# Two layer norms without a shift term, first norm by halves, a four-step gate guard, more idle matmuls and new job times in an eight-core adaLN block

## The chip, the cores and the metric

The kernel runs on all 8 cores of one Trainium2 chip. Each core works on half of the queries of one of four batch items and needs nothing from the other cores. The metric is the device time in microseconds (us) of the slowest core; lower is better. Times inside one execution are read from a profile and counted from that core's first instruction.

## What is computed

The reference, cut to what matters (4 batch items, 512 tokens, hidden width 256):

```python
mod = (silu(c) @ wmod)                      # six rows of 256 per batch item: sa, ca, ga, sb, cb, gb
ga = (2 * (ga >= 0) - 1) * maximum(abs(ga), 0.25)      # the gate guard, gb alike
h = layernorm(x) * (1 + ca) + sa
q, k, v = h @ Wq.T, h @ Wk.T, h @ Wv.T      # 16 query heads, 4 key/value heads of 128
attn = softmax(causal(q @ k.T))             # float32, no scaling
x = x + ga * (attn @ v @ Wo.T + bo)
h = layernorm(x) * (1 + cb) + sb
gate, up = h @ lut[gate_idx].T, h @ lut[up_idx].T      # 688 wide, weights out of a table of 16
x = x + gb * ((silu(gate) * up) @ lut[down_idx].T)
```

## The kernel before

Every core reads its 512 tokens (`xt`, 4 tiles of 128), normalises all of them, turns them into `h1T` on TensorE (jobs `h1`), and splits `h1T` and the weights into a high and a low float16 part so that Q, K, V and the scores come from three float16 products each (`split_product`, L540). The weights arrive in six chunks of 512 KB (`CHUNKS`: k, q of group 0, v, q of groups 1 to 3). Job `W n` makes the high part of chunk n (`w_hi`), job `Wlo n` the low part (`w_lo`).

Attention goes in 8 steps s: four groups of heads for the second tile of own queries (s = 0 to 3), then four for the first tile (s = 4 to 7). In a step, job `S` makes a score tile (PE L540, then the row maximum on VectorE L894, then the exponential on ScalarE L730); job `R` takes the reciprocal of the four row sums on VectorE (L902) and scales the four tiles on GpSimd (L997); `T` turns them on TensorE (L628) and ScalarE copies the result (L684); `PV` multiplies by the values (L640); `E` is ScalarE's copy of the result; `O` is the output projection (L648) with VectorE's sum behind it (L921). After `O` of step 3 and again of step 7, VectorE multiplies by the gate (L928), adds x (L931) and takes the statistics of the second layer norm; `h2` finishes the norm and turns it (L654), `gu` makes gate and up (L665), `dn` the down projection (L676), whose result VectorE gates and adds (L957, L959).

Beside all this the table weights are built: for each of three pieces VectorE makes four bit masks (L847), ScalarE (L707) and GpSimd (L1012) make eight interpolated arrays (`pair`), and VectorE merges them with seven predicated copies (`merge`, L865). The gate piece is n = 0, up 1, down 2.

Every engine runs its instructions in the order of one list. `schedule()` sorts jobs by a number computed from the table `WHEN`; each engine then walks the sorted list and issues its share of each job. So a changed number moves a job on all engines at once, and no engine looks past an instruction that waits. Four PSUM banks `gen` are used in turn: a job that writes one waits until the job four places ahead of it in that turn has been read out (`released`).

GpSimd does the power -1/2 of both norms (`root`, L980) and then minus mean times that (L982). `warm(n)` issues n matmuls of the identity by itself into a PSUM bank that nobody reads: 12 at the start (`WARM`), 6 behind the turned x (`WARM_MID`). `guard_gates` holds the two gate rows away from zero (L405 to L413), on VectorE.

## Time and profile before

| | us |
|---|---|
| three runs | 138.33, 148.87, 149.6 |
| their median | 148.87 |
| the profiled execution | 138.47 |
| its span, slowest core (core 2) | 136.7 |
| spans of the eight cores | 133.1 to 136.7 |

The profiled execution stands beside the 138.33 run; its time is 1.8 us more than the span of its slowest core, which is what lies around the program. Busy shares of that core: TensorE matmul 83%, VectorE 71%, ScalarE 56%, GpSimd 44%. The rows from the trace stand in a section of their own below; columns of the timeline are start, length, engine, line, operation, out<-in, count, and in brackets the idle time ahead with what ended it. One fp32 matmul of the program shows as two records, one fp16 matmul and one transpose as one.

### The profile page before, as it was taken

How to read it: one execution, taken by the hardware profiler on the slowest of the kernel's cores; microseconds unless marked ns; L12 is line 12 of the kernel's file. 1: busy time of each engine (PE TensorE's matmuls, PEld its weight loads, DVE VectorE, ACT ScalarE, POOL GpSimd, SP SyncE). 2: the span in 40 equal slices, each digit the busy share in tenths (PEclk: the TensorE clock that was granted, in tenths of full speed). 3: DMA queues.
4: the chain of work that ended last, by engine and by line, in shares of the span. 5: the costliest groups of instructions: out<-in, count | busy, mean ns of one | idle time of the engine just before them, and what ended most of it. 6: DMA issues, size and time to landing. Idle time of an engine off the chain costs nothing.

```text
span 136.7 us, 2001 instructions; the slowest of 8 cores (133.1 to 136.7 us)
## 1 busy us (share of the span) xinstructions
PE 113.2 (83%) x640; PEld 83.8 (61%) x640; DVE 96.3 (71%) x191; ACT 77.1 (56%) x152; POOL 60.7 (44%) x65
## 2 busy tenths in 40 slices
PE   5745299999979999998999999939720799997990
PEld 5645194864755668765768666728510479975970
DVE  0511992897993868888968879999989089662432
ACT  3000555569965769999999499694520741132210
POOL 3030418979604078649499524393599000020000
PEclk9965558999968999999999999999996589999999
DMA  3699999995410000000000000000000000001001
GB/s 95 193 296 303 341 348 190 184 249 191 45 19 0 5 0 2 0 0 0 0 5 2 0 0 7 0 0 0 0 0 0 0 2 0 5 0 38 0 0 38
DMA packets 3466, 8.74 MB, mean 64 GB/s; under 512 B 640, under 2 KB 1536, under 8 KB 3328
## 3 DMA queue, kind: packets, MB, share of 16 engines
q1 hardware_dynamic: 3024, 8.07, 18.2%
q0 software_dynamic: 432, 0.55, 5.0%
q8 instruction: 5, 0.08, 0.2%
q14 instruction: 5, 0.04, 0.1%
HBM read 10.00 MB, written 0.26 MB: 75 GB/s over the span
## 4 chain that ended last, share of the span: by engine, by line
PE 64%; DVE 10%; DMA 8%; issue 6%; POOL 5%; ACT 3%; SPq 2%; DVEq 0%; ACTq 0%; POOLq 0%
PE gen L540 24%; PE ot L640 12%; PE gen L665 8%; DMA stage<-wq_r 8%; PE pt L628 5%; PE gen L676 4%; PE gen L648 4%; PE gen L576 3%; DVE slot L865 3%; PE ot L547 2%; PE gen L583 2%; POOL rstd L980 2%; POOL prob L997 1%; DVE up_w L865 1%; POOL slot L1012 1%
## 5 line engine op out<-in xcount | busy, mean ns | idle before, releaser
L997 POOL TENSOR_SCALAR prob<-prob,rinv 128x512 f32<-128x512 f32 (+3 forms) x32 | 26.8, 856 | 20.3 <-DVE rinv L902 20.3
L865 DVE COPY_PREDICATED slot<-bits,slot 128x1376 f32<-128x1376 uint8 (+1 forms) x12 | 22.1, 1841 | 4.2 <-issue 4.0
L640 PE MATMUL ot<-stage,vS 128*128 128x512 f32 (+1 forms) x48 | 22.4, 569 | 2.2 <-ACT stage L684 2.2
L894 DVE CUSTOM_DVE_ANT_0 prob<-gen,mask 128x512 f32<-128x512 f32 (+3 forms) x32 | 15.2, 483 | 9.0 <-PE gen L540 8.0
L730 ACT ACTIVATE prob<-prob,nmax 128x512 f32<-128x512 f32 (+3 forms) x32 | 17.8, 557 | 4.6 <-DVE nmax L894 4.6
L707 ACT ACTIVATE slot<-bits,lutb,lutd 128x1376 f32<-128x1376 uint8 (+1 forms) x12 | 18.9, 1574 | 1.6 <-DVE down_w L865 1.6
L540 PE MATMUL gen<-kT,qT 128*128 128x512 f16 (+3 forms) x96 | 18.1, 299 | 0.0
L1012 POOL TENSOR_SCALAR slot<-bits,lutd,lutb 128x1376 f32<-128x1376 uint8 (+1 forms) x9 | 14.0, 1561 | 8.1 <-issue 7.8
L628 PEld LDWEIGHTS pt<-ident,prob 128*128 128x128 f32 x80 | 9.7, 141 | 8.6 <-POOL prob L997 3.9
L628 PE MATMUL pt<-ident,prob 128*128 128x128 f32 x80 | 12.3, 274 | 3.0 <-POOL prob L997 2.5
L648 PE MATMUL gen<-wo,stage 128*128 128x256 f32 x64 | 14.6, 379 | 0.0
L684 ACT ACTIVATE stage<-pt 128x512 f32<-128x512 f32 (+1 forms) x24 | 12.1, 514 | 3.1 <-PE pt L628 3.1
L540 PEld LDWEIGHTS gen<-kT,qT 128*128 128x128 f16 x96 | 9.1, 99 | 6.1 <-issue 2.8
L980 POOL TENSOR_TENSOR rstd<-mv,mhalf 128x1 f32<-128x1 f32 (+1 forms) x3 | 3.7, 1238 | 20.2 <-DVE mv L796 20.2
L648 PEld LDWEIGHTS gen<-wo,stage 128*128 128x128 f32 x64 | 11.8, 190 | 1.4
L640 PEld LDWEIGHTS ot<-stage,vS 128*128 128x128 f32 x48 | 8.7, 208 | 5.9 <-issue 2.7
L540 PE MATMUL gen<-h1T,wq 128*128 128x256 f16 x96 | 11.5, 273 | 0.0
L540 PEld LDWEIGHTS gen<-h1T,wq 128*128 128x128 f16 x96 | 9.4, 98 | 1.8
L770 ACT ACTIVATE act_t<-gen 128x256 f32<-128x256 f32 (+2 forms) x8 | 2.4, 326 | 12.6 <-PE gen L665 12.6
L547 PE MATMUL ot<-ident 128*128 128x128 f32 x36 | 7.1, 382 | 1.5 <-POOL ident L965 1.5
L665 PE MATMUL gen<-h2T,gate_w 128*128 128x128 f32 (+1 forms) x48 | 7.4, 278 | 1.0 <-ACT h2T L760 1.0
L547 PEld LDWEIGHTS ot<-ident 128*128 128x128 f32 x36 | 6.9, 294 | 1.5 <-POOL ident L965 1.5
(95 smaller groups left out, 190.0 us busy)
## 6 DMA issues: line engine op xcount, KB each, us to landing
stage<-wq_r SPq DMA_DIRECT2D x4, 512.0 KB, 11.3
wo<-wo_r SPq DMA_DIRECT2D x4, 512.0 KB, 19.2
early<-wm SPq DMA_DIRECT2D x1, 1024.0 KB, 13.1
early<-xk SPq DMA_DIRECT2D x2, 256.0 KB, 3.5
prob<-wm SPq DMA_DIRECT2D x1, 512.0 KB, 6.6
stage<-wk_r SPq DMA_DIRECT2D x1, 512.0 KB, 7.6
stage<-wv_r SPq DMA_DIRECT2D x1, 512.0 KB, 10.9
x<-xq SPq DMA_DIRECT2D x1, 256.0 KB, 12.9
```

Source lines behind the costliest of these rows:

```text
L540: mm = pe.matmul(dst, w(a), m(c), start=(n == 0 and k == 0), stop=(n == len(pairs) - 1 and k == 2))
L547: pe.matmul(ot_ps[0][:, 0:P], ident[:, :], ident[:, :], start=True, stop=True)
L628: mm = pe.transpose(pt_ps[n % 2][:, (m - first) * P:(m - first + 1) * P], prob[:, s % PRING, m, j * P:(j + 1) * P], ident[:, :])
L640: pe.matmul(ot_ps[s % 2][:, first * P:NR * P], vS[:, j, group_of(s), :], pT[:, n % PTRING, 0:(NR - first) * P], start=(j == order[0]), sto ...
L648: mm = pe.matmul(dst[:, 0:HID], oT[:, s % 2, h, :], wo[:, g * NR + h, :], start=(h == 0), stop=(h == NR - 1))
L665: mm = pe.matmul(dst[0:rows, (2 * k + u) * P:(2 * k + u + 1) * P], ffn_w[name][:, c, f * P:f * P + rows], h2T[:, c, :], start=(c == 0), st ...
L707: act.activation(slot_of(n, k), bit_of(n, 0), ACT.Identity, bias=lutb[:, 2 * k:2 * k + 1], scale=lutd[:, k:k + 1]).then_inc(pair_act, 1)
L730: act.activation(p, p, ACT.Exp, bias=nmax[:, s % PRING, m:m + 1], scale=-1.0, accum_out=rsum[:, s % PRING, m:m + 1]).then_inc(sc_exp, 1)
L865: dve.copy_predicated(slot_of(n, x), bit_of(n, b), slot_of(n, y)).then_inc(merged, 1)
L894: dve.tensor_tensor_reduce(out=prob[:, s % PRING, m, 0:keys], in0=bank[:, 0:keys], in1=mask[:, S - keys:S], scale=-1.0, scalar=-NEG, op0=A ...
L997: pool.tensor_scalar(p, p, rinv[:, s % PRING, m:m + 1], 0.0, ALU.mult, ALU.add).then_inc(p_norm, 1)
L1012: pool.tensor_scalar(slot_of(n, k), bit_of(n, 0), lutd[:, k:k + 1], lutb[:, 2 * k:2 * k + 1], ALU.mult, ALU.add).then_inc(pair_pool, 1)
```

## The change

- First layer norm: statistics, root and normalisation run in two halves of two tiles each, ahead of the job list. VectorE alone normalises, with mean and inverse deviation as the two scalars of one instruction (`normalise`, L785 after); the product minus mean times deviation on GpSimd, the sign change of the mean on VectorE and ScalarE's part of the normalisation are gone. TensorE turns each half as it comes (jobs `x`), with 6 idle matmuls behind each half and the modulation job `mod 0` between them.
- Second layer norm: GpSimd does one step (a job `root` of its own), VectorE normalises in job `h2`.
- Gate guard: four VectorE steps (two of them independent) in place of five.
- `WARM` is 26 in place of 12.
- The high part of chunk 0 (k) moves from VectorE to ScalarE, behind ScalarE's part of `h1`; VectorE keeps chunk 1.
- GpSimd's mask step is a job, and every number in `WHEN` is new, which moves jobs on all engines. GpSimd and PE now wait for `R` jobs by their place in the list, since step 7's `R` comes ahead of step 6's.

```diff
-WARM = 12
+WARM = 26
-W_ON_DVE = 2
+W_ON_DVE = (1,)
...
-    "norm4": 0.85, "norm5": 0.57, "norm6": 5.37, "norm7": 6.45,
+    "norm4": 3.63, "norm5": 0.96, "norm6": 7.69, "norm7": 3.09,
...
+            low_side = act_t[:, :, :, :].rearrange("p a b n -> p (a b n)")
+            gate = grow[:, :, :].rearrange("p a n -> p (a n)")
+            below = xn2[:, :].bitcast(I16)
+            dve.wait_ge(row_copy, 1)
+            dve.tensor_scalar(low_side, gate, -GUARD, None, ALU.min).then_inc(row_step, 1)
+            dve.tensor_scalar(below, gate, 0.0, None, ALU.is_lt).then_inc(row_step, 1)
+            dve.wait_ge(row_step, 2)
+            dve.tensor_scalar(gate, gate, GUARD, None, ALU.max).then_inc(row_step, 1)
+            dve.wait_ge(row_step, 3)
+            dve.copy_predicated(gate, below, low_side).then_inc(row_step, 1)
...
+                elif kind == "x":
+                    half = job[1]
+                    for t in range(half * NT // 2, (half + 1) * NT // 2):
+                        pe.wait_ge(ln_xn[0], t + 1)
+                        for c in range(NC):
+                            mm = pe.transpose(gen[BANK[("h1", c)]][:, t * P:(t + 1) * P], xt[:, t, c * P:(c + 1) * P], ident[:, :])
+                            if t == NT - 1:
+                                mm.then_inc(h1_mm, 1)
+                    warm(WARM_MID)
...
-                    pe.wait_ge(p_norm, NR * (s + 1))
+                    pe.wait_ge(p_norm, NR * nth("R", s))
...
+            def normalise(which, i, dst, src, n):
+                dve.wait_ge(ln_rstd[which], n)
+                dve.tensor_scalar(dst, src, mv[which][:, i, 0:1], rstd[which][:, i:i + 1],
+                                  ALU.subtract, ALU.mult).then_inc(ln_xn[which], 1)
...
-                pool.wait_ge(ln_eps[which], 2 * n)
+                pool.wait_ge(ln_eps[which], n)
                 pool.tensor_tensor(rstd[which][:, i], mv[which][:, i, 1], mhalf[:, i], ALU.pow).then_inc(ln_rstd[which], 1)
-                pool.wait_ge(ln_rstd[which], n)
-                pool.tensor_tensor(nmr[which][:, i], mv[which][:, i, 0], rstd[which][:, i], ALU.mult).then_inc(ln_nmr[which], 1)
```

ScalarE at the start of the program, before (wk, wq, wv are the high parts of weight chunks, early is x and the fp32 h1):

```order
L693 ACTIVATE cth<-cin 128x2 [waits c_in]
L684 ACTIVATE wv<-stage 128x1024 [waits chunk_in2]
L689 ACTIVATE early<-early,nmr1,rstd1 128x256 [waits ln1_nmr] x2
L714 ACTIVATE h1T<-gen2,modT 128x512 [waits mod_out,h1_mm]
L714 ACTIVATE early<-gen2,modT 128x512
L684 ACTIVATE wq<-stage 128x1024 [waits chunk_in3]
L684 ACTIVATE wq<-stage 128x1024 [waits chunk_in5]
```

and after:

```order
L684 ACTIVATE cth<-cin 128x2 [waits c_in]
L702 ACTIVATE h1T<-gen2,modT 128x512 [waits mod_out,h1_mm]
L702 ACTIVATE early<-gen2,modT 128x512
L681 ACTIVATE wk<-stage 128x1024 [waits chunk_in0]
L681 ACTIVATE wq<-stage 128x1024 [waits chunk_in3]
L681 ACTIVATE wv<-stage 128x1024 [waits chunk_in2]
L681 ACTIVATE kT<-gen3 128x512 [waits k_mm]
```

The value chunk no longer stands ahead of x, and the key chunk has come in behind `h1`.

TensorE behind the output projections of steps 1 and 2, before (pt is a `T` job, ot a `PV` job, of step 5 first and then of step 6; gen0 to gen2 are `O` of steps 3 to 5):

```order
L648 MATMUL gen3<-wo,stage 128x256 x3
L640 MATMUL ot1<-stage,vS 128x512 [waits ot_out,v_out,pt_act]
L640 MATMUL ot1<-stage,vS 128x256 [waits v_out,pt_act]
L628 MATMUL pt0<-ident,prob 128x128 [waits pt_act,p_norm]
L628 MATMUL pt0<-ident,prob 128x128 x3
L628 MATMUL pt1<-ident,prob 128x128 [waits pt_act,p_norm]
L628 MATMUL pt1<-ident,prob 128x128
L648 MATMUL gen0<-wo,stage 128x256 [waits wo_in3,ot_out,sc_max]
```

and after:

```order
L645 MATMUL gen3<-wo,stage 128x256 x3
L637 MATMUL ot1<-stage,vS 128x512 [waits ot_out,v_out,pt_act]
L625 MATMUL pt0<-ident,prob 128x128 [waits pt_act,p_norm]
L625 MATMUL pt0<-ident,prob 128x128 x3
L637 MATMUL ot1<-stage,vS 128x256 [waits v_out,pt_act]
L625 MATMUL pt1<-ident,prob 128x128 [waits pt_act,p_norm]
L625 MATMUL pt1<-ident,prob 128x128
L645 MATMUL gen0<-wo,stage 128x256 [waits wo_in3,ot_out,sc_max]
```

The last `PV` of step 5 now stands behind the first `T` of step 6, and that `T` waits for a semaphore that also counts step 7's four tiles.

VectorE around the result of the first down projection (outb), before:

```order
L796 TENSOR_SCALAR mv2<-mv2 128x1
L946 SCALAR_TENSOR_TENSOR act_t<-act_t,gen0 128x128 [waits gu_tanh]
...
L957 TENSOR_TENSOR outb<-gen1,grow 128x256 [waits dn_mm]
L959 TENSOR_TENSOR outb<-outb,x1 128x256 [waits dn_gate]
L946 SCALAR_TENSOR_TENSOR act_t<-act_t,gen3 128x256 [waits gu_tanh,dn_mm]
```

and after:

```order
L780 TENSOR_SCALAR mv2<-mv2 128x1 [waits ln2_mv]
L952 TENSOR_TENSOR outb<-gen1,grow 128x256 [waits dn_mm]
L954 TENSOR_TENSOR outb<-outb,x1 128x256 [waits dn_gate]
L785 TENSOR_SCALAR xn2<-x1,mv2,rstd2 128x256 [waits ln2_rstd,h2_mm]
L941 SCALAR_TENSOR_TENSOR act_t<-act_t,gen3 128x256 [waits gu_tanh,dn_mm]
```

The normalisation of the last tile (xn2), ScalarE's work before, stands behind two instructions that wait for the down projection of the other tile.

## Rows read from the trace of the kernel before

**Rows 1.** The page, part 2: granted TensorE clock in 40 slices of 3.42 us.

```profile
PEclk9965558999968999999999999999996589999999
```

**Rows 2.** The chain that ended last, in order of time, 13 to 44 us.

```profile
13.80 0.70 DVE wq L827
...
14.53 1.23 DVE wq L781
...
18.52 2.56 PE ot L547 x12
...
36.52 1.34 DVE gate_w L865
...
38.71 3.66 PE gen L576 x8
```

**Rows 3.** Timeline, the start and the first two steps.

```profile
1.52 4.38 PE L547 MATMUL ot<-ident 128*128 128x128 f32 x24 [1.52 <-POOL ident L965]
...
15.10 1.06 ACT L684 ACTIVATE wv<-stage 128x1024 f16<-128x1024 f32 x1 [10.75 <-DMA stage<-wv_r]
...
18.56 0.78 ACT L714 ACTIVATE h1T<-gen,modT 128x512 f16<-128x512 f32 x1 [1.42 <-PE gen L583]
...
20.87 3.14 PE L540 MATMUL gen<-h1T,wk 128*128 128x512 f16 x12
...
23.84 4.09 PE L540 MATMUL gen<-h1T,wq 128*128 128x256 f16 x36
...
35.26 1.84 PE L566 MATMUL gen<-csl,early 128*128 128x1 f32 x16
...
45.95 0.65 PE L540 MATMUL gen<-kT,qT 128*128 128x384 f16 x3
```

**Rows 4.** Windows of 34 to 44 us: core 0, then core 2.

```profile
core 0: us, PE busy (x) PEld busy (x) DVE busy (x) ACT busy (x) POOL busy (x), PEclk, DMA share, GB/s
34.00:44.00 10.00, 10.00 (x65) 7.08 (x66) 8.23 (x19) 9.13 (x21) 4.20 (x3) 1.00 0.24 22
...
34.00:44.00 10.00, 9.06 (x45) 6.16 (x43) 8.19 (x14) 7.56 (x13) 3.83 (x4) 0.83 0.23 22
```

**Rows 5.** The page, part 5: ScalarE's interpolated arrays.

```profile
L707 ACT ACTIVATE slot<-bits,lutb,lutd 128x1376 f32<-128x1376 uint8 (+1 forms) x12 | 18.9, 1574 | 1.6 <-DVE down_w L865 1.6
```

**Rows 6.** Timeline, 77 to 112 us.

```profile
77.57 1.72 POOL L997 TENSOR_SCALAR prob<-prob,rinv 128x256 f32<-128x256 f32 x4 [1.70 <-DVE rinv L902]
...
87.79 4.05 POOL L997 TENSOR_SCALAR prob<-prob,rinv 128x256 f32<-128x256 f32 x4 [4.36 <-DVE rinv L902]
...
88.01 1.69 DVE L865 COPY_PREDICATED up_w<-bits,slot 128x1376 f32<-128x1376 uint8 x1
...
92.15 1.99 DVE L413 TENSOR_TENSOR grow<-grow,act_t 128x512 f32<-128x512 f32 x1
...
92.98 5.34 PE L648 MATMUL gen<-wo,stage 128*128 128x256 f32 x24
...
98.79 0.42 DVE L921 TENSOR_TENSOR acc<-gen,acc 128x256 f32<-128x256 f32 x1
...
101.05 0.14 DVE L796 TENSOR_SCALAR mv<-mv 128x1 f32<-128x1 f32 x1
...
102.36 2.13 POOL L980 TENSOR_TENSOR rstd<-mv,mhalf 128x1 f32<-128x1 f32 x1
...
104.57 1.28 POOL L982 TENSOR_TENSOR nmr<-mv,rstd 128x1 f32<-128x1 f32 x1
...
111.33 0.61 PE L665 MATMUL gen<-h2T,gate_w 128*128 128x128 f32 x4
```

**Rows 7.** Timeline, 120 to 125 us: the turn from one query tile to the other.

```profile
120.35 3.07 PE L676 MATMUL gen<-down_w,hidT 128*128 128x256 f32 x12
...
120.98 0.55 POOL L980 TENSOR_TENSOR rstd<-mv,mhalf 128x1 f32<-128x1 f32 x1 [15.13 <-DVE mv L796]
...
123.34 0.44 PE L654 MATMUL gen<-ident,xn 128*128 128x128 f32 x2
...
124.77 0.68 PE L665 MATMUL gen<-h2T,gate_w 128*128 128x128 f32 x4 [0.99 <-ACT h2T L760]
```

More of the change, by code:

```diff
@@ L176, in schedule @@
     at = {}
-    for n, job in enumerate([("norm1",), ("mod", 0), ("h1", 0), ("h1", 1)]):
-        at[job] = PROLOGUE - 1 + 0.1 * n
+    for n, job in enumerate([("x", 0), ("mod", 0), ("x", 1), ("h1", 0), ("h1", 1)]):
+        at[job] = PROLOGUE - 8 + 0.1 * n
     for n in range(3):
@@ L197, in schedule @@
         at[("idx", n)] = PROLOGUE + when[f"i{n}"]
+    at[("mask",)] = PROLOGUE + when["mask"]
     at[("rows",)] = when["rows"]
@@ L214, in schedule @@
     at[("h2", 1)] = at[("O", NG - 1)] + when["second"]
+    for i in range(QT):
+        at[("root", i)] = at[("O", NG * (QT - i) - 1)] + when["root"]
     for n in range(FT // 2):
@@ L329, in block_program @@
         mask = sb("mask", [P, S], F32)
+        place = sb("place", [P, P + 1], F32)
         mhalf = sb("mhalf", [P, NT], F32)
[L331 removed]
         key_at, query_at = place[:, 0:P], place[:, P:P + 1]
@@ L651, in _ @@
                 elif kind == "h2":
-                    pe.wait_ge(ln2_xn, nth(*job))
+                    pe.wait_ge(ln_xn[1], nth(*job))
                     for c in range(NC):
@@ L696, in _ @@
                 bank = gen[BANK[job]] if kind in IN_GEN else None
-                if kind == "norm1":
-                    for i in range(1, NT, 2):
-                        normalise(0, i, 1, ln_xn_act)
-                if kind == "W" and job[1] >= W_ON_DVE:
+                if kind == "W" and job[1] not in W_ON_DVE:
                     n = job[1]
@@ L815, in _ @@
                 bank = gen[BANK[job]] if kind in IN_GEN else None
-                if kind == "norm1":
-                    dve.wait_ge(ln_nmr[0], 1)
-                    for i in range(0, NT, 2):
-                        dve.tensor_scalar(xt[:, i, :], xt[:, i, :], rstd[0][:, i:i + 1], nmr[0][:, i:i + 1],
-                                          ALU.mult, ALU.add).then_inc(ln_xn_dve, 1)
-                    pairs = lutb[:, :].rearrange("p (k two) -> p k two", two=2)
-                    dve.wait_ge(lut_in, 16)
-                    dve.tensor_tensor(lutd[:, :], pairs[:, :, 1], pairs[:, :, 0], ALU.subtract).then_inc(lut_diff, 1)
-                elif kind == "W" and job[1] < W_ON_DVE:
+                if kind == "W" and job[1] in W_ON_DVE:
                     n = job[1]
@@ L839, in _ @@
                     n, b = job[1:]
+                    if n == 0 and b == 0:
+                        pairs = lutb[:, :].rearrange("p (k two) -> p k two", two=2)
+                        dve.wait_ge(lut_in, 16)
+                        dve.tensor_tensor(lutd[:, :], pairs[:, :, 1], pairs[:, :, 0], ALU.subtract).then_inc(lut_diff, 1)
                     dve.wait_ge(idx_in[n], 16)
@@ L934, in _ @@
                         aggregate(1, i, n + 1)
-                        variance(1, slice(i, i + 1), n + 1)
+                        spread(1, slice(i, i + 1), n + 1)
+                elif kind == "h2":
+                    i, n = job[1], nth(*job)
+                    if n > 1:
+                        dve.wait_ge(h2_mm, n - 1)
+                    normalise(1, i, xn2[:, :], x1[:, i, :], n)
                 elif kind == "gu":
@@ L977, in root @@
             def root(which, i, n):
-                pool.wait_ge(ln_eps[which], 2 * n)
+                pool.wait_ge(ln_eps[which], n)
                 pool.tensor_tensor(rstd[which][:, i], mv[which][:, i, 1], mhalf[:, i], ALU.pow).then_inc(ln_rstd[which], 1)
-                pool.wait_ge(ln_rstd[which], n)
-                pool.tensor_tensor(nmr[which][:, i], mv[which][:, i, 0], rstd[which][:, i], ALU.mult).then_inc(ln_nmr[which], 1)
-            root(0, slice(0, NT), 1)
-            pool.wait_ge(pos_in, 16)
-            pool.wait_ge(mask_0, 1)
-            pool.tensor_scalar(mask[:, S - P:S], key_at, query_at, NEG,
-                               ALU.is_gt, ALU.mult).then_inc(mask_set, 1)
+            for half in range(2):
+                root(0, slice(half * NT // 2, (half + 1) * NT // 2), half + 1)
             for job in SCHEDULE:
@@ L1001, in _ @@
                     load_indices(n)
+                elif kind == "root":
+                    root(1, slice(job[1], job[1] + 1), nth(*job))
                 elif kind == "Wlo" and job[1] >= WLO_ON_POOL:
@@ L1013, in _ @@
                                        ALU.mult, ALU.add).then_inc(pair_pool, 1)
-                elif kind == "gates" and GATES_ENGINE == "p":
-                    guard_gates(pool)
-                elif kind == "h2":
-                    i = job[1]
-                    root(1, slice(i, i + 1), nth(*job))
 def by_partition(a, tiles=None):
```

116 lines of the change are left out of this document (45 added, 71 removed), and 6 rows, old and new, of the table WHEN.

## Prediction

> **What bounds the kernel now.** I read the page first: TensorE is the busiest engine, and its granted clock falls from full (2.4 GHz) to half (1.2 GHz) in three places: slices 3 to 6 (7 to 20 us), slice 11 (38 to 41 us) and slices 30 to 32 (103 to 110 us) [rows 1]. Then the chain that ended last. Up to 20.9 us it is a weight chunk's DMA, two VectorE steps on that chunk, and idle matmuls that stand ahead of the first product [rows 2]. From there to 84 us it is TensorE's own products, but for one place: at 36.5 us a predicated copy of VectorE holds back a row maximum, TensorE stands still, and the gate rows' product takes 3.66 us [rows 2]. From 84 to 106 us TensorE has run out of work: VectorE's copies, GpSimd's scaling and root, and ScalarE's normalisation are the chain [rows 6]. From 106.7 us it is TensorE again, with a pause between the two query tiles [rows 7]. So I price the start, the place at 38 us, and the stretch from 84 us on; between 45 and 84 us TensorE has the same products before and after and hides the rest.
>
> The sum is made against the profiled execution, 138.47 us (span 136.7 and 1.8 around it). The median of the three runs is 148.87, but 138.33 is one of the three; I forecast the time of an execution like the profiled one, and 2% of it (2.8 us) is about what a measurement of this kernel can tell from no change.
>
> **The start.** Before, x is normalised only behind the split of chunk 1, at 15.8 us, because VectorE's list has chunk 1 first: 0.70 and 1.23 us from 13.80 on [rows 2]. After, VectorE normalises by halves before the list; x is there by about 10 us. But TensorE is not: 12 idle matmuls took 4.38 us from 1.52 [rows 3], 0.365 each, so 26 take 9.5 and end at 11.0. Behind them 4 transposes (0.4), 6 idle matmuls (2.2), `mod 0` (1.84 at full clock, as its twin at 35.26 [rows 3]) and 4 transposes (0.4) end at 15.9, and the last 6 idle ones at 18.1. The same sum says that TensorE never rests, so I take the full clock. ScalarE's two steps on `h1` (0.78 each) and then the key chunk (1.06, the price of the value chunk [rows 3]) start at 16.0 and end at 18.6: the first K product starts there, against 20.87 [rows 3], a gain of 2.2. Part of it goes back: VectorE now has both halves of `h1` low (1.3), the low part of chunk 0 (1.2), and both parts of chunk 1 (1.9 [rows 2]) in a row from 17.5, so Q 0 starts at 22.1 against 23.84 [rows 3]. **Gain 1.7.** Bounds: 0 if the two `h1` steps and the chunk each come a little later than the idle matmuls let them, 2.9 if the key chunk is not late.
>
> **The place at 38 us.** `S 1 0` now stands ahead of `mod 1`, and `rows` four jobs later. Before, core 2 was idle there for about 0.9 us and at clock 0.83 over 34 to 44 us; core 0 had neither, with TensorE busy 10.00 of 10.00 us at clock 1.00 [rows 4]. The gate product's 3.66 us [rows 2] is twice what half the clock would leave of it, so up to 0.9 + 1.8 = 2.7 us are to be had. I do not take them all, because ScalarE becomes the bound: between the first row maximum (29.4) and the copy of the second V product it has three arrays at 1.57 [rows 5], six exponentials, three copies out of PSUM and one weight chunk (1.06 [rows 3]), 13.9 us, so that copy ends at 43.3 and `S 1 3`, which waits for its bank, starts there; before it started at 45.95 [rows 3]. 45.95 - 43.3 = 2.6 in all, **0.9 more than the start gave**. If the clock falls here too (`mod 1`'s one-column products lie next to a wait in both kernels) this term is -0.2; if ScalarE's exponentials are shorter than the 0.9 that I count, it is 1.8.
>
> **From 84 us.** I keep before's times here and subtract the 2.6 at the end. The guard took VectorE 4.4 us, from the end of the copy at 89.7 to 94.14 [rows 6], of which its last step 1.99 [rows 6]; four steps at the 0.6 that the other four average are 2.4, so VectorE has 2.0 less to do. That gain hides, since the next thing is late. `R 7` now runs ahead of `R 6` on GpSimd, and `T 6` waits for both. `R 6` ran 87.79 to 91.84 [rows 6]; after, both start at about 90.0, behind the exponentials of step 7, and take two times 1.72 (`R 5`'s four tiles at 77.57) to two times 4.05 [rows 6]. I take 6.6, near the slow end, since VectorE's predicated copies fill this stretch: `T 6` at 96.6 against 92.3.
> GpSimd's root, the same instruction, took 2.13 us beside one of those copies and 0.55 us beside small steps [rows 6, 7]. The Trainium skill, GPSIMD Engine Reference, section 1 (Specifications), says that GpSimd shares its SBUF interfaces with VectorE and contends with instructions that have two SBUF inputs or run in a two-port mode; the trace agrees. Taken at its word it puts both sets at two times 4.05, `T 6` at 98.1 and the time 1.5 us higher than my sum.
> Behind `T 6` stand the last `PV 5` and then three `O` of 5.34 us [rows 6]. TensorE has done under 1 us of work since 88.7, so I expect half the clock on the first of it: `O 3` ends at 101.4, `O 5` at 105.0 (before 98.3). VectorE's sums and statistics of `O 3` took 2.4 us from 98.79 to 101.19 [rows 6]; after, they end at 103.8. Then comes what the change removes: before, the root (2.13, beside a copy), the product (1.28 [rows 6]) and ScalarE's 0.6 led to 106.6; after, the root costs 0.55 [rows 7], hidden behind `O 5`, and the normalisation is 0.45 on VectorE behind the sum of `O 5`, 106.0. Turning it, `T 7` and four `PV` stand between that and `gu 1 0`, 4.2 us with the clock full again; so `gu 1 0` starts at 110.2, against 111.33 [rows 6]. **Gain 1.1**; bounds 4.0 (`T 6` at 93.4, full clock) and -1.5 (two times 4.05, and one tile held by the next copy).
> The second of the two norms loses. Its root still costs 0.55 at 120.98 [rows 7], off the path, and its normalisation used to be ready when the down projection ended, so that TensorE turned it at 123.34 and went on at 124.77, 4.42 us after `dn 1` began [rows 7]. Now it stands behind VectorE's two steps on `outb`, which wait for `dn 1`: 3.07 + 0.15, two steps of 0.42, the normalisation 0.42, turning 0.45 and ScalarE's copy 0.5 with their hand-overs make 5.9. **Loss 1.5**, certain by the order; 3.3 if the clock drops in the longer pause.
>
> A rule that speaks for the change: the Trainium skill, VectorE: DVE Perf Modes, section on the perf-mode tier table, has a float32 tensor_scalar from SBUF do two elements in the time in which tensor_tensor does one, so the guard would gain beyond one step less. By it the guard would be 0.2 to 0.3 us cheaper still; the sum does not use it.
>
> Sum: 138.47 - 1.7 - 0.9 - 1.1 + 1.5 = 136.3 us. **136.3.**
>
> **Rivals.**
> 1. **GpSimd's two sets are short** (or TensorE keeps its clock through the pause). For it: `R 5` took 1.72 us [rows 6]. Against it: the nearest set, in this very stretch, took 4.05 [rows 6]. Then `gu 1 0` gains 3.5 in place of 1.1, and with ScalarE's stretch at 1.2: 133.5 us. Chance 0.28.
> 2. **The order costs the front of the program**, or the idle matmuls do not hold the clock: if it falls over `mod 0` and its neighbours, as it did beside `mod 1`, the first K products run at half the clock, 1.3 us, or the gate product does, 1.8: 137.9 us. Chance 0.17.
> 3. **Slower: `T 6` behind `R 7`.** TensorE had 8.4 us of slack between `O 5` (98.3) and the turning of h2 (106.7). If `R 6` ends at 98.5, the queue behind it (`PV 5`, three `O` at half clock, the sum, the normalisation) reaches 108.5 in place of 106.6, `gu 1 0` loses 1.5 in place of gaining 1.1, the pause between the tiles costs 2.5, and the front gives 1.7: 138.47 - 1.7 + 1.5 + 2.5 = 140.8 us. It decides from `R 6` ending later than about 97.5 on before's clock. For it: GpSimd's first tile of a set waited out a whole copy each time. Against it: it needs three waits at once. Chance 0.10.
> 4. **The new norm does nothing for the time**: the first is hidden by the idle matmuls, the second by `O 5`, and the job times only move waits: within 1 us of before, inside rival 2's number.
> 5. My forecast, 136.3: chance 0.45.
>
> **How the numbers follow.** The forecast's own bounds are 135 to 137.7, by the terms above. Rival 1 lies at 132 to 135, rival 2 at 137 to 139, rival 3 at 139.5 to 141. Leaving out the outer tenth on each side: 132.6 to 139.6. Faster by over 2% means under 135.7: all of rival 1 and a quarter of the forecast, 0.40. Slower by over 2% means over 141.2: a third of rival 3 and mishaps that I don't name, 0.06. Within 2%: 0.54.
>
> **What the profile after would show.** Start: the idle matmuls end at 11.0, clock 1.00 until 30 us, first K product at 18.6, Q 0 at 22.1. At 38 us: no half clock; `S 1 3` at 43.3. At 84 us before's picture 2.6 us earlier. Then `T 6` some 4 us later than before relative to step 7's scores, `O 3` at half clock, `h2`'s turning just behind `O 5`; and between `dn 1`'s end and the second `gu` 2.8 us in place of 1.35. The prediction is wrong if the shift at 84 us is below 1 or above 4, if `T 6` isn't held, or if the clock falls where I have it full.

## The result, and the profile after

The changed kernel is slower: 142.82 us in the profiled execution and 143.2 as the median of its undisturbed ones, against 138.35 for the kernel before; the ratio is 1.035 with a 95% interval of 1.023 to 1.048. The forecast was 136.3 with a range up to 139.6. Some executions of both kernels have a core pair at a lower clock and take 145 to 154 us; they are left out, and the others are called undisturbed.

The profiled execution adds up against the one before: spans 136.7 and 141.0 us, 4.3 more, and the slowest core of each is at the same point when its last score product starts, 84.23 and 84.15 us. So all 4.3 us come behind it.

The page, part 2, granted TensorE clock in 40 slices of 3.5 us, answers [rows 1]:

```profile
PEclk9999999999658999999999999955569999997799
```

The start is at the full clock (2.4 GHz) up to 35 us. Half clock (1.2 GHz) comes at 36 to 43, at 91 to 104, and again near 130 us.

The start, timeline of core 5 (the slowest), TensorE, start and length in us, answers [rows 3]:

```profile
1.52 8.05 PE L542 MATMUL ot<-ident 128*128 128x128 f32 x52 [1.52 <-POOL ident L960]
...
11.18 1.84 PE L561 MATMUL gen<-csl,prob 128*128 128x1 f32 x16
...
20.17 2.78 PE L535 MATMUL gen<-h1T,wq 128*128 128x256 f16 x24 [0.77 <-DVE wq L765]
...
35.10 2.34 PE L561 MATMUL gen<-csl,early 128*128 128x1 f32 x16 [1.27 <-issue]
...
45.69 0.49 PE L535 MATMUL gen<-kT,qT 128*128 128x384 f16 x2
```

The idle matmuls are shorter than I had them (0.31 us each), and Q 0 is 3.7 us ahead of the core in [rows 3]. But `mod 1` waits for its load (issued at 16.40, 18.6 us under way), and `S 1 3` is at 45.69, where it was. The half clock at 36 to 43 us is not on every core: cores 5, 6 and 7 have it and need 54.2 to 56.5 us from `S 0 0` to the last score product; cores 0 to 4 do not and need 52.1 to 52.3.

The same stretch on core 0, GpSimd, VectorE and TensorE:

```profile
16.46 1.04 PE L535 MATMUL gen<-h1T,wk 128*128 128x512 f16 x4 [1.15 <-ACT wk L681]
...
17.62 1.19 POOL L1002 TENSOR_SCALAR stage<-stage 128x1024 f32<-128x1024 f32 x1 [0.34 <-ACT wq L681]
17.82 1.53 DVE L813 TENSOR_SCALAR wq<-stage 128x1024 f16<-128x1024 f32 x1
...
18.89 2.43 POOL L1004 TENSOR_TENSOR wq<-stage,wq 128x1024 f16<-128x1024 f32 x1
19.38 3.02 DVE L765 SCALAR_TENSOR_TENSOR wq<-stage,wq 128x1024 f16<-128x1024 f32 x1
...
22.55 4.20 PE L535 MATMUL gen<-h1T,wq 128*128 128x256 f16 x24 [2.69 <-DVE wq L765]
```

On cores 0 to 3 VectorE's two steps on the first Q weights stand beside GpSimd's two on the fourth chunk and take 1.53 and 3.02 us; in [rows 2] they took 0.70 and 1.23. TensorE waits 2.69 us and then runs Q 0 at a clock of 0.61 (24 to 28 us). From Q 0 to `S 0 0` it takes 8.2 us on these cores for the 6.54 of the kernel before. On the other four it takes 7.5, with a pause of 0.8 us for VectorE's low part of the keys: 3.14 us of VectorE's work on the value chunk stands ahead of that.

Windows of core 5: the stretch and its length in us, then busy us and instructions of PE, PEld, DVE, ACT, POOL, granted clock, DMA share, GB/s; answers [rows 4], and the stretches behind:

```profile
36.00:40.00 4.00, 4.00 (x17) 2.32 (x17) 2.52 (x4) 3.39 (x8) 2.28 (x2) 0.55 0.04 12
40.00:44.00 4.00, 4.00 (x14) 2.56 (x12) 1.70 (x6) 2.12 (x5) 2.02 (x2) 0.59 0.00 0
...
92.00:96.00 4.00, 1.95 (x2) 0.37 (x2) 3.93 (x8) 1.65 (x2) 4.00 (x5) 0.50 0.00 0
96.00:100.00 4.00, 0.92 (x5) 0.92 (x6) 1.65 (x1) 0.00 (x0) 4.00 (x5) 0.50 0.00 0
100.00:104.00 4.00, 4.00 (x12) 3.17 (x12) 0.00 (x0) 2.53 (x3) 0.63 (x1) 0.50 0.00 0
...
128.00:132.00 4.00, 4.00 (x24) 4.00 (x23) 0.84 (x2) 0.39 (x1) 0.00 (x0) 0.57 0.00 0
```

Timeline of core 5 from 87 us, answers [rows 6]:

```profile
87.97 3.27 POOL L1009 TENSOR_SCALAR slot<-bits,lutd,lutb 128x1536 f32<-128x1536 uint8 x1 [1.98 <-issue]
...
91.23 7.80 POOL L987 TENSOR_SCALAR prob<-prob,rinv 128x256 f32<-128x256 f32 x8
...
93.49 0.40 DVE L406 TENSOR_SCALAR act_t<-grow 128x512 f32<-128x512 f32 x1
...
94.81 0.77 DVE L411 COPY_PREDICATED grow<-xn,act_t 128x512 f32<-128x512 int16 x1
...
99.08 1.12 PE L625 MATMUL pt<-ident,prob 128*128 128x128 f32 x4 [5.13 <-POOL prob L987]
...
101.27 7.04 PE L645 MATMUL gen<-wo,stage 128*128 128x256 f32 x24
...
107.26 0.57 POOL L975 TENSOR_TENSOR rstd<-mv,mhalf 128x1 f32<-128x1 f32 x1 [6.63 <-DVE mv L780]
...
109.24 0.41 PE L651 MATMUL gen<-ident,xn 128*128 128x128 f32 x2 [0.93 <-DVE xn L785]
...
112.72 0.49 PE L662 MATMUL gen<-h2T,gate_w 128*128 128x128 f32 x3
```

GpSimd's lookup (3.27) and the eight scalings of R 7 and R 6 (7.80) stand in one row, and `T 6` starts when they end. The guard is 2.0 us long (93.49 to 95.5), the root 0.57 and the normalisation 0.41. The removed work is gone, but what is late is `T 6`, not this chain.

The chain that ended last, behind `dn 1`, answers [rows 7]: start us, us, what.

```profile
122.00 2.80 PE gen L673 x12
...
125.63 0.42 DVE xn L785
...
126.18 0.42 PE gen L651 x2
...
127.58 7.33 PE gen L662 x48
```

Two output steps, the normalisation and two hand-overs now stand between `dn 1` and the turning; `gu 0` follows 5.74 us behind `dn 1`'s start (121.84 in the timeline) where it was 4.42, and its products take 7.33 us because the clock halved.

### The profile page after: what moved, and what is told of

Read it like the earlier page. It is cut to its first block and busy times, and to the rows that moved or that the text cites. A ratio compares the mean times of both kernels' runs of the same rounds, so it can differ in the third digit from the quotient of the medians.

```text
span 141.0 us, 2075 instructions; the slowest of 8 cores (136.0 to 141.0 us)
## 1 busy us (share of the span) xinstructions
PE 119.6 (85%) x680; PEld 88.2 (63%) x680; DVE 96.7 (69%) x191; ACT 75.9 (54%) x149; POOL 63.0 (45%) x63
## 5 line engine op out<-in xcount | busy, mean ns | idle before, releaser
L987 POOL TENSOR_SCALAR prob<-prob,rinv 128x512 f32<-128x512 f32 (+3 forms) x32 | 29.7, 944 | 14.2 <-DVE rinv L892 14.2
L637 PE MATMUL ot<-stage,vS 128*128 128x512 f32 (+1 forms) x48 | 22.5, 562 | 3.1 <-ACT stage L681 3.1
L855 DVE COPY_PREDICATED slot<-bits,slot 128x1376 f32<-128x1376 uint8 (+1 forms) x12 | 21.5, 1794 | 0.3 <-issue 0.2
L535 PE MATMUL gen<-kT,qT 128*128 128x512 f16 (+3 forms) x96 | 19.3, 313 | 0.3 <-DVE kT L765 0.3
L1009 POOL TENSOR_SCALAR slot<-bits,lutd,lutb 128x1376 f32<-128x1376 uint8 (+1 forms) x9 | 15.5, 1727 | 6.3 <-issue 6.2
L625 PE MATMUL pt<-ident,prob 128*128 128x128 f32 x80 | 13.2, 286 | 5.7 <-POOL prob L987 5.1
L645 PE MATMUL gen<-wo,stage 128*128 128x256 f32 x64 | 16.4, 412 | 0.0
L975 POOL TENSOR_TENSOR rstd<-mv,mhalf 128x2 f32<-128x2 f32 (+1 forms) x4 | 2.6, 638 | 28.7 <-DVE mv L780 28.7
L645 PEld LDWEIGHTS gen<-wo,stage 128*128 128x128 f32 x64 | 13.1, 211 | 2.1 <-issue 0.2
L542 PE MATMUL ot<-ident 128*128 128x128 f32 x76 | 11.1, 313 | 1.5 <-POOL ident L960 1.5
L542 PEld LDWEIGHTS ot<-ident 128*128 128x128 f32 x76 | 10.7, 228 | 1.5 <-POOL ident L960 1.5
L662 PE MATMUL gen<-h2T,gate_w 128*128 128x128 f32 (+1 forms) x48 | 8.3, 302 | 1.0 <-ACT h2T L744 1.0
## 6 DMA issues: line engine op xcount, KB each, us to landing
early<-wm SPq DMA_DIRECT2D x1, 1024.0 KB, 18.6
```

Of the source, the lines that this page charges most:

```text
L535: mm = pe.matmul(dst, w(a), m(c), start=(n == 0 and k == 0), stop=(n == len(pairs) - 1 and k == 2))
L542: pe.matmul(ot_ps[0][:, 0:P], ident[:, :], ident[:, :], start=True, stop=True)
L625: mm = pe.transpose(pt_ps[n % 2][:, (m - first) * P:(m - first + 1) * P], prob[:, s % PRING, m, j * P:(j + 1) * P], ident[:, :])
L637: pe.matmul(ot_ps[s % 2][:, first * P:NR * P], vS[:, j, group_of(s), :], pT[:, n % PTRING, 0:(NR - first) * P], start=(j == order[0]), sto ...
L645: mm = pe.matmul(dst[:, 0:HID], oT[:, s % 2, h, :], wo[:, g * NR + h, :], start=(h == 0), stop=(h == NR - 1))
L662: mm = pe.matmul(dst[0:rows, (2 * k + u) * P:(2 * k + u + 1) * P], ffn_w[name][:, c, f * P:f * P + rows], h2T[:, c, :], start=(c == 0), st ...
```

## The experiments

Each kernel was read in the same way, from its profiled execution: on all eight cores the start of TensorE's first product of K, Q 0, `S 0 0`, of the last score product, `T 6`, `gu 1 0`, `dn 1`, and the end of its work. The table has medians of the eight cores, in us; "time" is the median of the undisturbed executions (one alone for e2, e4, e11, e13 and e15). Behind the bar stand four stages: from the last score product to `T 6`, from the last score product to `gu 1 0`, from there to `dn 1`, and from `dn 1` to the end.

```
kernel                time    K    Q 0  S 0 0  last S | T6-lastS gu-lastS dn-gu end-dn
before               138.35  19.6  22.6  29.1   82.9  |   8.09    27.2    9.02  13.19
after                143.2   16.4  21.5  29.3   82.9  |  14.94    27.9    9.12  16.13
e1 R6 then R7        142.5   16.2  22.0  30.0   83.0  |  11.70    25.2   10.03* 17.1*
e2 R6 early          138.0   16.2  22.3  29.8   83.2  |   9.69    23.5   10.03* 17.6*
e3 norm first        143.4   16.4  22.4  29.4   82.9  |  14.94    28.5*  10.03* 15.60*
e4 old job times     141.6   17.3  23.8  30.6   82.8  |   8.09    24.1    9.88* 18.0*
e5 norm first, warm  141.2   16.4  22.5  30.0   83.5  |  14.94    28.0    9.12  13.96
e6 = e2 and e5       136.2   16.0  22.0  29.5   84.4  |   9.70    22.7    9.12  13.96
e7 Q weights first   142.8   16.1  19.4  26.6   82.3  |  14.95    27.9    9.12  16.14
e8 before, R7 first  139.4   19.1  21.7  28.6   82.4  |  14.91    27.8    9.02  13.50
e9 wm1 first         141.8   15.9  22.0  30.0   82.8  |  14.95    28.1    9.12  16.13
e10 = e6, e7, e9     134.1   16.2  19.4  26.1   79.2  |   9.69    22.8    9.12  13.96
e11 12 idle          144.5   13.6  17.1  26.4   82.5  |  14.94    28.4    9.12  16.14
e13 = e10, 12 idle   135.0   13.9  17.1  26.3   79.2  |   9.70    23.4   10.03* 15.1*
e14 after again      147.1   15.8  21.0  28.9   83.2  |  14.92    28.8*  10.95* 18.0*
e15 = e7 and e9      145.2   16.3  19.5  27.0   81.3  |  14.94    28.3   10.03* 17.1*
e16 = e15, 12 idle   143.0   13.5  16.8  25.7   78.3  |  14.92    28.1   10.03* 17.1*
e17 = e10 again      133.8   16.2  19.4  26.5   80.5  |   9.69    22.6    9.12  13.96
e18 = e13 again      132.5   13.7  16.9  25.7   78.3  |   9.69    22.7    9.12  13.96
```

The kernels ran on five chips: e1 to e4, e5 to e8, e9 to e12, e13 to e16, e17 and e18. Ratios to the kernel before are given on the chips of e5 to e8 (where it took 139.7) and of e17 and e18 (138.84). A star marks medians that are moved by cores whose granted clock stood at 0.81 in the last third of the program; the profiled executions of e2 and e16 are such, at 141.2 and 142.2 us. Without it `T6-lastS`, `dn-gu` and `end-dn` repeat to 0.05 us from chip to chip; `gu-lastS` does not, for kernels alike in this stage it is 27.9 to 28.4. So I read the stages. Times of different chips differ by more than some of the effects here, and where two are set side by side the stage behind them is the evidence. On the chip of e5 to e8 the clock also stood at 0.81 on some cores between 25 and 48 us, which lengthens the way to the last score product there.

**e1 and e2: the order of R 6 and R 7.**

```diff
-    "norm4": 3.63, "norm5": 0.96, "norm6": 7.69, "norm7": 3.09,
+    "norm4": 3.63, "norm5": 0.96, "norm6": 6.40, "norm7": 3.09,   # e1
+    "norm4": 3.63, "norm5": 0.96, "norm6": 5.20, "norm7": 3.09,   # e2
```

> The changed kernel with the two GpSimd sets R 7 and R 6 in the other order (norm6 6.40 for 7.69). Theory GpSimd: TensorE's turning T 6 started at 99.08 us because it waits for eight scalings, of which the last four belong to R 7's neighbour; with R 6 first it waits for four (3.9 us less), so T 6 starts near 95.2, gu 1 0 near 110 instead of 112.7, and the time falls by 2 to 3.5 us, to about 140.5. Theory tail: what costs is behind dn 1 (the normalising step behind the output steps, and the clock falling there), the pause before O 3 being hidden as before: within 0.7 us of the changed kernel. Theory start: the loss stands already at 50 us on half the cores: no change either.

> The changed kernel with R 6 ahead of both the reciprocal of R 7 and the GpSimd lookup step (norm6 5.20). Theory GpSimd: R 6 starts at about 87 instead of 91.2 and ends near 91, T 6 starts near 92, TensorE's pause of 5 to 6 us before it goes nearly away, its clock stays at 1.00 there, and the time falls by 3 to 5 us, to about 139.5, level with the kernel before or 1 us above. If the lookup steps moved behind it hold O 6 or gu 1 0 in its place, the fall is under 2 us. Theory tail and theory start: no change over 0.7 us.

The swap alone brings `T 6` 3.2 us nearer to the last score product and `gu 1 0` 2.7. The time is only 0.7 lower, on another chip, and less than expected: four of its cores had the clock at 0.81 and spans near 140, the others 133.7 to 137.5. With R 6 ahead of the lookup too, `T 6` is 5.2 nearer and `gu 1 0` 4.4 (5.2 in e6, at full clock), and the one execution without the lower clock took 138.0 us, with a median core's span of 134.8 us for 139.4. So the place of these two sets is worth some 5 us in the changed kernel.

**e8: the same place in the kernel before.**

```diff
+for job in (("R", 6), ("R", 7)):
+    SCHEDULE.remove(job)
+    SCHEDULE.insert(SCHEDULE.index(("merge", 1, 6)) + 1, job)
```

The waits for `R` count by the place in the list here too, as in the changed kernel.

> The kernel before with nothing changed but the place of two GpSimd sets: R 7 and then R 6 behind the lookup step, as the changed kernel has them. Theory GpSimd: T 6 starts 15 us behind the last score product instead of 8.1, TensorE's clock is at 0.50 when it starts, and the stretch from the last score product to gu 1 0 grows from 27.3 us by 0.5 to 1.5 us (the pause before the second normalisation shrinks, since R 7 is early), the time by as much. If instead the two sets in a row cost nothing net, it stays within 0.5 us, and the changed kernel's loss is the tail alone.

`T 6` is held exactly as in the changed kernel (14.91), and yet `gu 1 0` comes only 0.6 later and the ratio to the kernel before is 0.999 (0.991 to 1.007). Timeline of e8, core 5:

```profile
88.54 8.01 POOL L1000 TENSOR_SCALAR prob<-prob,rinv 128x256 f32<-128x256 f32 x8
...
96.60 1.54 PE L631 MATMUL pt<-ident,prob 128*128 128x128 f32 x6 [6.65 <-POOL prob L1000]
...
106.89 0.41 PE L657 MATMUL gen<-ident,xn 128*128 128x128 f32 x2 [1.38 <-ACT xn L692]
```

And the kernel before, core 2:

```profile
106.69 0.66 PE L654 MATMUL gen<-ident,xn 128*128 128x128 f32 x2 [4.97 <-ACT xn L689]
```

The kernel before had slack there: its second norm was the later of two waits, and TensorE paused 4.97 us in front of that turning, 1.38 in e8. The change takes that wait away and then spends what it won on `T 6`.

**e4: the changed code with the old job times.**

> The changed kernel's code with the job times of the kernel before (the two keys that it lacks set to 1.96 and 1.61, so that root stands where h2 stood). If the loss comes from the new times (the order R 7, R 6 above all), this one is at 136 to 139.5, at or below the kernel before (138.35); the gain over before is what the norms, the halves and the guard are worth alone. If it comes from the code (normalising on VectorE behind the output steps, weights on ScalarE and VectorE), it stays at 142 to 144.

`T 6` is back at 8.09, and `gu 1 0` stands 24.1 us behind the last score product against 27.2: the code alone is worth 3.1 us in this stage. The new job times cost 3.8 there, more than all of it. What e4 wins it loses in the tail: with the old times too, the turning behind `dn 1` waits 1.39 us for VectorE and the next products 0.99, and the clock falls (18.0, with 0.81 around it). Its time, 141.6, lies above the 136 to 139.5 that I expected if the times were all of the loss.

**e3 and e5: the tail.** e3 puts VectorE's normalisation of the second tile ahead of the output steps; e5 adds three idle matmuls behind `dn 1` and three behind the turning.

```diff
-            for job in SCHEDULE:
+            ahead = [job for job in SCHEDULE if job != ("h2", 0)]
+            ahead.insert(ahead.index(("dn", 1)), ("h2", 0))
+            for job in ahead:                     # VectorE's list
...
                     mm.then_inc(h2_mm, 1)
+                    if nth(*job) > 1:
+                        warm(3)                   # e5
...
                     mm.then_inc(dn_mm, 1)
+                    if nth(*job) == 1:
+                        warm(TAIL)                # e5, TAIL = 3
```

> The changed kernel with VectorE normalising the second row tile ahead of the output steps of dn 1 instead of behind them. Theory tail: dn 1's start to gu 0 0 falls from 5.74 to about 4.6 us, and with a shorter pause the clock does not fall at 128 us, so the time falls by 1.1 (clock falls all the same) to 3 us (it does not), to 140.6 to 142.5. Theory GpSimd: only the 1.1 us or less. Theory start: nothing over 0.7 us.

> The changed kernel with VectorE normalising the second row tile ahead of the output steps, and three idle matmuls behind dn 1 and three behind the turning that follows. Theory clock (the pauses of 0.84 and 0.99 us between dn 1 and gu 0 0 halve the clock for the next 3.4 us, about 1.7 us of time; normalising first alone left it halved): with the pauses filled the granted clock stays at 1.00, and dn 1 to the end of TensorE's work falls from 15.6 us (normalising first alone) to 13.5 to 13.9. Rival (the clock falls for another reason, or the idle matmuls delay the turning by as much): 15 us or more. Time against the changed kernel: 2 to 2.5 us less by the first, under 1 us by the second.

Normalising first gives 0.5 us (16.13 to 15.60), not the 1.1 that I expected, because the root now ends 3.1 us behind `dn 1`'s start, 1.2 before (0.8 us of pause remain): the new times put `O 7` right ahead of `dn 1`. The clock halves all the same on three of the four cores that had it full ahead of this place. Timeline of e3, core 2, then windows of the same:

```profile
121.28 0.41 DVE L785 TENSOR_SCALAR xn<-x,mv,rstd 128x256 f32<-128x256 f32 x1 [0.76 <-POOL rstd L977]
...
123.24 1.11 PE L662 MATMUL gen<-h2T,gate_w 128*128 128x128 f32 x4 [0.99 <-ACT h2T L744]
```

```profile
124.00:128.00 4.00, 4.00 (x26) 4.00 (x26) 0.55 (x2) 0.39 (x1) 0.00 (x0) 0.66 0.00 0
```

The fourth, core 3, has the same two pauses and keeps its clock; its tail is 13.97:

```profile
124.27 0.41 PE L651 MATMUL gen<-ident,xn 128*128 128x128 f32 x2 [0.85 <-DVE xn L785]
125.67 0.68 PE L662 MATMUL gen<-h2T,gate_w 128*128 128x128 f32 x4 [0.99 <-ACT h2T L744]
```

The other four cores were at 0.81, paused 0.3 us ahead of the turning and 0.99 behind it, and did not fall further (15.61). So the pauses can halve the clock and need not; what decides is open. Timeline of e5, core 2:

```profile
125.27 0.94 PE L543 MATMUL ot<-ident 128*128 128x128 f32 x6
...
126.19 0.41 PE L652 MATMUL gen<-ident,xn 128*128 128x128 f32 x2
...
127.58 0.68 PE L665 MATMUL gen<-h2T,gate_w 128*128 128x128 f32 x4 [0.32 <-ACT h2T L749]
```

A gate product of four records takes 1.11 us in e3 and 0.68 in e5. With the pauses filled the stage is 13.96 on every core, 2.2 less than in the changed kernel and as long as on core 3 of e3: the idle matmuls take no time of their own there, they keep the clock.

**e6: both ends.**

> The two repairs together: R 6 ahead of the reciprocal of R 7 and the GpSimd lookup step, the normalising step first, the idle matmuls in the tail. If the loss is made up of the GpSimd sets (4.5 us) and the tail (2.5 us) and of nothing else, the undisturbed cores have spans of 131 to 133 us and the time is 135 to 136, below the kernel before (138.35). If shorter pauses are paid back by a clock of 0.81 from 104 us on (seen on some cores of the runs with R 6 first), the slowest core stays at 138 to 139 and the time at 140 to 141.

The time is 136.2 us, ratio 0.975 (0.961 to 0.989) to the kernel before on the same chip. The two repairs account for the whole loss and more.

**e7, e9, e15: the start.** e7 makes the high part of the first Q weights on ScalarE, e9 issues the 1 MB load of `wm1` ahead of the four of `wo`, e15 does both.

```diff
-W_ON_DVE = (1,)                                # e7
+W_ON_DVE = ()
...
+SCHEDULE.remove(("W", 1))                      # e7
+SCHEDULE.insert(SCHEDULE.index(("W", 3)), ("W", 1))
...
-            for g in range(NG):                # e9: the loop over wo, from here
...
             load_wm(1)
+            for g in range(NG):                # to here
```

> The changed kernel with the high part of the first Q weights made by ScalarE right behind that of the K weights, instead of by VectorE behind the low part of K's. Theory weights (the first K product came 3.3 us earlier but Q 0 only 1.1 and S 0 0 not at all, because VectorE's 1.5 + 3.0 us on these weights stand side by side with GpSimd's work on the fourth block): Q 0 starts near 20 on all cores instead of 22.5 on half of them, and S 0 0 near 28. Whether the time falls tells if the start matters at all: 1 to 2 us less if the S stage is bound by its start, nothing if by VectorE and ScalarE behind it.

> The changed kernel with the 1 MB load of wm1 issued ahead of the four loads of wo instead of behind them. Theory load: cores whose S 0 0 comes at 27.5 (three of the eight) lose their 2 to 3 us at mod 1, which waits for a load that lands at 35 to 36.5, and the clock is halved for the next 6 us there; with the load 2 MB nearer to the front it lands before 32, mod 1 and rows run at full clock, and S 0 0 to the last score product takes 52.2 us on every core instead of 52 to 56.5. The time falls by 0.5 to 1.5 us. Rival (the stretch is bound by VectorE and ScalarE): 53 to 56 us as before and no change of the time.

> The changed kernel with the two repairs of the start alone (the high part of the first Q weights on ScalarE first, the load of wm1 ahead of wo). If it was the two together that kept the start's gain from the last score product: last score product near 79 to 80 us on most cores for 82.6, time 1.5 to 3 us below the changed kernel's on the same chip. If the gain needs nothing of this and came in the kernel with all repairs from elsewhere: under 1 us.

e7 brings `S 0 0` 2.7 us forward, and the last score product 0.6: the stretch between grows from 52.3 to 55.9. Six of its cores stood at 0.81 for part of the time between 25 and 38 us, so part of that growth may not be e7's own; of the two that never did, one takes 52.1 and one 55.9. e9 alone does nothing to the medians. Together (e15) the last score product comes 1.9 us earlier than in e14, the changed kernel on the same chip. The time is 1.9 less too (145.2 for 147.1), but all cores of e14 ended at 0.81 and four of e15, so it proves little. The 1.9 is less than the 3 us that I expected at the last score product, and cores spread from 79.2 to 83.2. Each of seven cores pauses 1.2 to 1.8 us at about 31 to 33 us; on four of them the clock then halves for the next 3 to 7 us, on cores 3, 4 and 7 (1.2 to 1.3 us) it does not. In e9, core 2, `mod 1` no longer waits for the load, but the product ahead of it for VectorE (1.16 us), and the clock was 0.50 at 38 to 42 us all the same. So the load is not the only cause, and what decides is left open.

**e10, e17: all repairs.**

> All repairs together: R 6 early, the normalising step first, idle matmuls in the tail, the high part of the first Q weights on ScalarE, the load of wm1 ahead of wo. If the start counts once mod 1 doesn't wait: S 0 0 near 26.5, last score product near 79 to 80, spans of 128 to 130, time 132 to 133. If the start is lost in the S stage for another reason: as the two repairs of the end alone, 135 to 136.5.

> The kernel with all repairs and 26 idle matmuls once more, beside the same with 12 on one chip: 133.5 to 134.2, last score product at a median of 79 to 81.

They took 134.1 and 133.8 us. Timeline of e10, core 4:

```profile
17.16 1.22 DVE L772 SCALAR_TENSOR_TENSOR wq<-stage,wq 128x1024 f16<-128x1024 f32 x1
...
19.04 2.78 PE L538 MATMUL gen<-h1T,wq 128*128 128x256 f16 x24
...
32.93 1.84 PE L564 MATMUL gen<-csl,early 128*128 128x1 f32 x16
```

VectorE's step is 1.22 again, Q 0 starts at 19.04 and `mod 1` runs at full clock.

**e11, e13, e16, e18: 12 idle matmuls for 26.**

> The changed kernel with 12 idle matmuls at the start as before instead of 26. If these hold the clock (the changed kernel's is at 1.00 from 8 us on, that of the kernel before at 0.5 to 0.8 from 8 to 20), the clock is at 0.5 somewhere between 8 and 20 us here, mod 0 takes 2.5 to 4 us for 1.84, the first K product comes 1 to 2 us later; the time is 0 to 1 us more, since what is won at the start hardly reaches the last score product. If they cost (a queue in front of the first turning), the time falls.

> All repairs and 12 idle matmuls at the start for 26. With 12 alone the first K product came at 13.7 for 16.3 us, and Q 0 at 17.1, but S 0 0 only at 25 to 28. If the second half of the start (VectorE's low parts, the loads) sets S 0 0, it stays at 25.5 to 26 and the time at 133 to 134, as with 26. If the 2.6 us reach through, spans are near 126 and the time is 131 to 132. If the K product's earlier start opens a pause behind it that halves the clock (as with 12 alone at 24 to 28 us), 135.

> The start pair and 12 idle matmuls: K at 13.7. By the same reasons: last score product at 79 or below if the pause behind the K product doesn't halve the clock; 81 to 83 if it does. Time against the start pair: minus 1 to plus 1 us.

> The same with 12 idle matmuls. If the 14 more are only a queue ahead of the first turning (2.6 us), the last score product comes 1 to 2.9 us earlier than with 26 and the time is 1 to 2 us less. If the earlier start is paid back by pauses and halved clocks behind it, or by the 0.81 of the clock from 108 us on, the time is the same or up to 1.5 us more.

In e11 the clock did not fall between 8 and 20 us: it stayed at 1.00 on all cores, `mod 0` took 1.84, and K came 2.7 us earlier. The 14 added idle matmuls are a queue in front of the first turning. (With 12, one core each of e13 and e16 had the clock near 0.6 at 12 to 16 us, none with 26.) Timeline of e11, core 3:

```profile
1.52 5.17 PE L542 MATMUL ot<-ident 128*128 128x128 f32 x24 [1.52 <-POOL ident L960]
6.89 0.77 PE L580 MATMUL gen<-ident,early 128*128 128x128 f32 x4 [0.20 <-DVE early L785]
...
36.15 2.83 PE L561 MATMUL gen<-csl,early 128*128 128x1 f32 x16 [3.08 <-issue]
```

x is ready when the twelfth ends. In that kernel the gain goes into a wait of 3.08 us for `wm1`'s load. With both start repairs (e16) the last score product is at 78.3 for 81.3, but little of that is shown to come from K. Against the same kernel with 26, `S 0 0` is 0.8 (e18) and 1.3 (e16) earlier and in e13 0.2 later; the rest is the clock at 32 to 44 us, halved on four cores of e15 and of e17, on none of e16 and on one of e18. On one chip all repairs with 26 take 133.8 (ratio 0.967, 0.958 to 0.976) and with 12 take 132.5 (0.951, 0.940 to 0.962). That is the best kernel here, 4.9% faster than the one before; the two intervals overlap.

**e14** is the changed kernel again.

> The changed kernel itself, on the chip of the two start kernels, so that they are read against it: 142.8 to 144, spans of 136 to 141.

It took 147.1 us there, 3 more than expected; every core had the clock of 0.81 from 108 us on. It serves for the stages ahead of that alone.

**e12: the guard alone**, four steps in the kernel before.

> The kernel before with the guard of the gates in four steps of VectorE for five, and nothing else. By the prediction the guard (4.4 us on VectorE at 89.6, now 2.0) is hidden behind GpSimd's scalings and TensorE's wait: within 0.5 us of the kernel before. If VectorE's queue there counts (the sums of O 1 and O 2 and the lookups behind it), up to 2 us less.

In time nothing can be told: its one undisturbed execution took 140.0 us. But its profiled execution has two cores, 6 and 7, that never stood at 0.81, and they show what the guard is worth. Timeline of e12, core 6, whose last score product starts at 83.50:

```profile
98.80 0.87 PE L626 MATMUL pt<-ident,prob 128*128 128x128 f32 x6 [1.21 <-POOL prob L995]
104.65 0.66 PE L652 MATMUL gen<-ident,xn 128*128 128x128 f32 x2 [4.98 <-ACT xn L687]
```

The turning of the second norm follows the last score product by 21.1 us on both cores, by 22.5 in the kernel before (106.69 on core 2), and `gu 1 0` by 26.4 for 27.2. VectorE reaches the reciprocal of `R 7` and the sums behind the guard earlier, and GpSimd's scalings, its lookup and the root follow. So in the kernel before the guard is not hidden: four steps for five are worth 1.3 us at that turning and 0.8 at `gu 1 0`, a part of the 3.1 that e4 shows for the whole code.

## Why the prediction was wrong

Against the profiled execution the forecast missed by 6.5 us (142.8 for 136.3): 2.5 for the shift that the front should have given, 2.6 for the stretch from 84 us to `gu 1 0`, 1.3 for the tail, 0.1 for the rest.

- **The start, gain 1.7: wrong as a gain.** The position, Q 0 at 22.1, was near (22.5 on four cores, 19.9 to 20.6 on the others). But I held it against core 2 of [rows 3], the latest at the start: the median core before had Q 0 at 22.6 and `S 0 0` at 29.1, and after at 21.5 and 29.3. I also let VectorE's 1.9 us for the Q weights stand although GpSimd now worked beside it; it was 4.6 us on four cores. And I carried the gain at Q 0 on to the scores unchanged, where the way to `S 0 0` grew from 6.5 to 7.5 and 8.2 us; with VectorE relieved (e7) it is 6.5 again on three cores. That it takes 26 idle matmuls to hold the clock was wrong too (e11): the 14 added ones delay the first turning.
- **The place at 38 us, 0.9 more and no half clock: failed.** The clock halved there on the slowest core, and `S 1 3` started at 45.69 for 43.3. (On cores 0 to 4 it did not: `S 0 0` to the last score product took 52.1 to 52.3 us for the 53.7 to 53.9 of seven cores before, a gain of 1.5 for my 0.9; but it stands behind a start that gained nothing.) I had looked at `mod 1` as work, not as a wait for a load that had to be issued behind `h1` and four others. The bound for the clock (-0.2) was set for this term alone; it takes the start's gain as well.
- **`T 6` at 96.6: the step that failed in the middle.** It was 99.08. Of the 2.5 us, 1.2 is a late start of the two sets (I had 90.0, it was 91.2), since GpSimd's lookup stands ahead of them, took 3.27 us and had no term in my sum; and 1.2 is their length, 7.80 for 6.6. The end near two times 4.05 was the right one. That the length comes from VectorE's copies beside them is argued: no run took the copies away. The Trainium skill, GPSIMD Engine Reference, section 1 (Specifications), has GpSimd share its SBUF interfaces with VectorE. By that rule I had put `T 6` at 98.1 in the prediction, and the trace agrees with its length for the two sets (8.1, measured 7.80).
- **Rival 3 is what happened.** Its condition was R 6 ending later than 97.5; it ended at 99.03. It had `gu 1 0` 1.5 later (1.4 was measured, 112.72 against 111.33) and 2.5 for the pause between the tiles (2.9 measured). Its 140.8 had the front's gain of 1.7 in it, which did not come; without it it says 142.5. I gave it 0.10 because "it needs three waits at once"; in fact it needed one, GpSimd's row of work: the lookup, then two sets whose length could be read in [rows 6]. e2 shows that this row is the cause: with R 6 ahead of it `T 6` comes 5.2 us earlier.
- **The second norm, +1.5, 3.3 with the clock: 2.8** (2.9 to the end of TensorE's work). The longer way cost 1.3 (5.74 for 4.42), the clock the rest. e3 and e5 show that moving VectorE's step alone gives 0.5 back and filling the pauses 1.65 more. That `O 7` had moved up to `dn 1` I had not priced, since I had its root "off the path". The clock fell on all eight cores, so its fall should have been the forecast here; that it need not fall is shown by core 3 of e3.
- **The guard, the root and the norm shrink: right** (2.0 us for my 2.4, 0.57, 0.41). That the guard's gain hides holds in the changed kernel, behind `T 6`; in the kernel before it does not (e12). e4 shows that the code would have been worth 3.1 us in this stage had the job times stayed as they were; 0.8 of that is the guard's (e12).

That the new code loses and the new times win was neither my forecast nor true: the code wins 3.1 in the middle and loses 2.9 in the tail, and the times lose 3.8.

## What to carry to other kernels

A removed wait is worth what the next one leaves: before pricing it, list every engine's row of work up to the point where they meet; in the old kernel a `T 6` 6.8 us later cost 0.6 at `gu 1 0`, in the new one nearly all of its delay. A shift at the start must be followed to the first wait on a load or another engine, and compared with the median core, not the slowest. A pause that is added in front of dense products should be priced with and without the halved clock behind it. A few idle matmuls inside the pause, where nothing queues behind them, bought that back here; in front of work that could start they delayed it by their whole length.
